# Moving the side work of a Strassen 1x1-convolution kernel to other steps of its jobs

**Trace summary.** The page is one execution under the profiler, slowest core; times in us unless marked ns, Lnnn a source line. Parts: engine busy times, 40 slices in busy tenths (PEclk is TensorE's granted clock), DMA queues, the critical chain, the costliest instruction groups (busy, mean ns, idle before and its releaser), DMA issues.

```text
span 2759.8 us, 26991 instructions
## 1 busy us (share of the span) xinstructions
PE 2439.1 (88%) x10256; PEld 2011.5 (73%) x10256; DVE 1763.4 (64%) x1945; ACT 1361.1 (49%) x1419; POOL 676.2 (25%) x427
## 2 busy tenths in 40 slices
PE   2765889899989999899998999899988999989995
PEld 2554777788777887777786887778877777777784
DVE  6554557665677648676576666677576764766654
ACT  3543533566237643565435662366534654346631
POOL 0212320334002530143203331034301442033320
PEclk6887999899999999999998999999999999998998
DMA  5536575666576565765656666665557656575633
GB/s 212 194 110 231 186 245 194 233 216 237 191 251 231 181 228 170 284 216 186 232 194 240 218 239 199 212 231 210 207 194 272 225 166 232 194 278 195 218 139 115
DMA packets 172209, 579.88 MB, mean 210 GB/s; under 512 B 24112, under 2 KB 32560, under 8 KB 138800
## 3 DMA queue, kind: packets, MB, share of 16 engines
q1 hardware_dynamic: 148080, 530.96, 55.1%
q10 hardware_dynamic: 24000, 47.19, 4.8%
HBM read 506.36 MB, written 71.75 MB: 209 GB/s over the span
## 4 chain that ended last, share of the span: by engine, by line
PE 42%; DVE 22%; DMA 13%; POOL 7%; issue 7%; ACT 7%; SPq 1%; POOLq 0%; ACTq 0%; DVEq 0%
PE products L616 14%; PE products L618 13%; PE products L619 13%; POOL sqsum L882 6%; DMA r_dram<-scal 5%; DMA xs<-in_x 5%; DVE a_lo L922 4%; ACT a_hi L683 3%; DVE grp L945 3%; DVE grp L978 3%; DVE grp L964 2%; DVE ystat L984 2%; ACT sq L673 2%; DVE grp L954 2%; DVE xs L1050 1%
## 5 line engine op out<-in xcount | busy, mean ns | idle before, releaser
L616 PE MATMUL products<-a_hi,wr 128*128 128x512 f32 x3168 | 1294.9, 409 | 35.3 <-DVE grp L978 29.7
L618 PE MATMUL products<-a_hi,wr 128*128 128x512 f32 x3168 | 1275.4, 403 | 0.0
L619 PE MATMUL products<-a_lo,wr 128*128 128x512 f32 x3168 | 1272.5, 402 | 0.0
L922 DVE TENSOR_TENSOR a_lo<-grp,a_hi 128x1536 fp32r<-128x1536 f32 x288 | 511.4, 1776 | 553.4 <-ACT a_hi L683 553.3
L616 PEld LDWEIGHTS products<-a_hi,wr 128*128 128x128 f32 x3168 | 624.9, 197 | 170.3 <-issue 41.6
L683 ACT ACTIVATE a_hi<-grp 128x1536 fp32r<-128x1536 f32 x288 | 426.4, 1481 | 627.2 <-PE products L619 451.9
L619 PEld LDWEIGHTS products<-a_lo,wr 128*128 128x128 f32 x3168 | 620.3, 196 | 136.0
L618 PEld LDWEIGHTS products<-a_hi,wr 128*128 128x128 f32 x3168 | 623.0, 197 | 128.0
L882 POOL TENSOR_TENSOR sqsum<-sqsum,sq 128x512 f32<-128x512 f32 x256 | 484.4, 1892 | 184.1 <-ACT sq L673 169.0
L690 ACT ACTIVATE grp<-grp,vec 128x512 f32<-128x512 f32 x384 | 282.7, 805 | 243.0 <-DVE grp L964 243.0
L660 ACT ACTIVATE grp<-products,vec 128x512 f32<-128x512 f32 x384 | 249.4, 685 | 181.5 <-PE products L619 181.5
(11 more groups left out here) (72 smaller groups left out, 767.2 us busy)
## 6 DMA issues: line engine op xcount, KB each, us to landing
wr<-w_dram SPq DMA_DIRECT2D x249, 1152.0 KB, 6.3
grp<-in_x SPq DMA_DIRECT2D x64, 768.0 KB, 8.8
grp<-in_x SPq DMA_DIRECT2D x32, 1536.0 KB, 11.1
out<-grp ACTq DMA_DIRECT2D x60, 768.0 KB, 7.2
xs<-in_x SPq DMA_DIRECT2D x84, 512.0 KB, 4.8
xs<-in_L_conv_W SPq DMA_DIRECT2D x44, 384.0 KB, 5.6
bc<-r_dram SPq DMA_DIRECT2D x64, 256.0 KB, 5.1
w_dram<-grp SPq DMA_DIRECT2D x33, 384.0 KB, 2.8
```

The costliest lines, as they stand in the source:

```text
L616: nc.tensor.matmul(acc, hi, a_hi[:, a, c, :], start=(fresh and c == 0), stop=False, skip_group_check=True)
L618: nc.tensor.matmul(acc, lo, a_hi[:, a, c, :], start=False, stop=False, skip_group_check=True)
L619: mm = nc.tensor.matmul(acc, hi, a_lo[:, a, c, :], start=False, stop=(c == HALF - 1), skip_group_check=True)
L922: nc.vector.tensor_tensor(a_lo[:, m % OPS], operand(n, j), a_hi[:, m % OPS].bitcast(F32), ALU.subtract) \
```

**Old kernel.**

| what | value |
|---|---|
| median of three runs | 2756.87 us |
| profiled execution / its span | 2761.58 us / 2759.8 us |
| PE (TensorE matmul) busy | 2439.1 us, 88% |
| DVE (VectorE) busy | 1763.4 us, 64% |
| ACT (ScalarE) busy | 1361.1 us, 49% |
| POOL (GpSimd) busy | 676.2 us, 25% |
| mean DMA rate | 210 GB/s |
| spacing of matmuls in the chain of waits, granted clock high / low | 0.23 / 0.43 us |
| first product starts, in the chain of waits | 59.24 us |
| head, in the chain: statistics of the second image; three block sums of W1 | 7.14 us; 3.82 us |
| end, in the chain: means to DRAM and back to all partitions | 1.43 us + 3.36 us |

**Reference program.**

```python
def reference(x, W1, b1, g1, beta1, W2, b2, g2, beta2, W3, b3, LW, Lb):   # x: (16, 768, 32, 32) f32
    h = conv1x1(group_norm(x, 32 groups), W1) + b1
    h = gelu(layernorm_c(h) * g1 + beta1)          # over the 768 channels of a pixel
    h = conv1x1(h, W2) + b2
    h = gelu(layernorm_c(h) * g2 + beta2)
    x = x + conv1x1(h, W3) + b3
    y = group_norm(x, 32 groups)
    gate = clip((mean_hw(y) @ LW.T + Lb) / 6 + 0.5, 0, 1)   # one number per image and channel
    return x + y * gate
```

**Change tried.**

- The small sums of image b's and a's output statistics (`gy`) use the PSUM bank `turn`, the others `small`; each kind has its own counters. TensorE does them after the first nine matmuls of a step (plane 1), not at its start. `gx` of image a and the `gy` sums are otherwise at the same steps or one later.
- The broadcast of the reciprocal roots is issued one step later (steps 3 and 4), and VectorE's `normalise` calls stand at steps 4, 4, 5, 6 in place of 3, 4, 5, 5; some high parts are made before the squares and copies, not after.
- Image a's statistics are taken in place from the x that is loaded anyway (`x_stats_here`); only image b's are read separately into `xs`, 6 reads a pair in place of 12. The x of the next image a is asked for two steps earlier.
- `squeeze` rows of LW go two at a time, at other steps and from other buffers; half of each gate application (`excite`) moves to other steps.
- In the making of W2 and W3, four staging buffers replace two, transposes alternate between two PSUM banks, block sums go to GpSimd, and the pieces are spread over jobs 0 and 1 by a table; the raw W2 is asked for after the four sums of W1's parts, not after all seven parts of W1. W3's halves go two a step.
- Head: x is loaded before W1, the statistics and the group sums of image 0 stand before W1's transposes, and the second image's statistics move into job 0. End: the means of the last image are spread by a diagonal matrix and two matmuls, not through DRAM.

Core of the diff (a line of "..." marks what is left out; `low_w1`, `low_piece`, `square`, `copy_out` and others keep their work):

```diff
-        found += [(2, ("ln0", n - 1)), (3, ("ln1", n - 1))]
+        found += [(2, 1, ("ln0", n - 1)), (3, 1, ("ln1", n - 1))]
     if r == 5:
         if q + 1 < PAIRS:
-            found += [(1, ("gx1", 2 * q + 2)), (2, ("gx2", 2 * q + 2))]
-        found += [(2, ("yg1", 2 * q)), (3, ("yg2", 2 * q))]
+            found += [(2, 1, ("gx1", 2 * q + 2)), (3, 1, ("gx2", 2 * q + 2))]
+        found += [(2, 1, ("yg1", 2 * q)), (3, 1, ("yg2", 2 * q))]
     if r == 0:
-        found += [(1, ("gx1", 2 * q + 1)), (2, ("gx2", 2 * q + 1))]
+        first = 1 if q > 0 else 5
+        found += [(first, 1, ("gx1", 2 * q + 1)), (first + 1, 1, ("gx2", 2 * q + 1))]
         if q > 0:
-            found += [(2, ("yg1", 2 * q - 1)), (3, ("yg2", 2 * q - 1))]
-    return sorted(found, key=lambda f: f[0])
+            found += [(2, 1, ("yg1", 2 * q - 1)), (3, 1, ("yg2", 2 * q - 1))]
+    return found
...
+W2_TURN = {(0, 6, 2): (0, 1), (0, 7, 1): (2, 3), (1, 3, 2): (4, 5), (1, 4, 1): (6, 7), (1, 5, 1): (8, 9),
+           (1, 6, 2): (10, 11)}
+W2_TAKE = {(0, 6): (0, 1), (0, 7): (2, 3), (1, 3): (4, 5), (1, 4): (6, 7), (1, 6): (8, 9, 10, 11)}
+W2_MAKE = {(0, 7): (0, 3), (1, 1): (3, 7), (1, 4): (7, 10), (1, 5): (10, 14), (1, 6): (14, 17), (1, 7): (17, 21)}
+W2_STORE = {(1, 1): 3, (1, 2): 7, (1, 5): 10, (1, 6): 14, (1, 7): 21}
...
-XS_LOAD = {("a", 0): (3, 6), ("a", 1): (3, 7), ("a", 2): (4, 2), ("a", 3): (4, 3), ("a", 4): (4, 4), ("a", 5): (4, 5),
-           ("b", 0): (4, 7), ("b", 1): (4, 7), ("b", 2): (4, 8), ("b", 3): (5, 1), ("b", 4): (5, 3), ("b", 5): (5, 4)}
-XS_ITEMS = list(XS_USE)
+XS_LOAD = {(4, 8): (0,), (5, 1): (1,), (5, 3): (2,), (5, 4): (3,), (5, 6): (4,), (5, 7): (5,)}
...
+                if t >= 2:
+                    sp.wait_ge(xstat_ready, 24 * (q + 1) + 12 + 2 * (t - 1))
                 elif q > 0:
                     sp.wait_ge(z_ready, 12 * q)
                 else:
-                    sp.wait_ge(piece_ready, N_W2)
-                sp.dma_start(xs[:, no % 2, :], x_v[2 * (q + 1) + (which == "b"), :, t, :]).then_inc(xs_loaded[no % 2], 16)
+                    wait_pieces(sp, N_W2 + N_W3 - 1)
+                sp.dma_start(xs_plane(t), x_v[2 * q + 3, :, t, :]).then_inc(xs_loaded[t % 2], 16)
...
-                    if n > 0 and fast(n - 1) and k in (2, 3):
-                        spread_rstd(n - 1, k - 2)
...
+                    if n > 1 and fast(n - 1) and k in (3, 4):
+                        spread_rstd(n - 1, k - 3)
...
-            spread_means(B - 1)
...
+            def gy_sum(im, second):
+                claim("turn", gy_read, 2 * im + 1 + second)
+                pe.wait_ge(yg_step, 2 * im + 1 + second)
+                src = gs[:, 1, 4:5] if second else gs[:, 1, 0:1]
+                nc.tensor.matmul(turn[:, 0:1], gmean[:], src, start=True, stop=True).then_inc(gy_made, 1)
...
-                for when, key in small_at(n):
-                    if when == k:
-                        do_small(n, key)
...
-                        turns(n, k, 1)
+                    for when, plane, (what, whose) in small_at(n):
+                        if when == k and plane == c:
+                            do_small(what, whose)
+                    if c > 0:
+                        turns(n, k, c)
...
+            gy_sum(B - 1, 0)
+            gy_sum(B - 1, 1)
+            pe.wait_ge(diag_ready, 1)
+            pe.wait_ge(x1_ready, 12 * plains(JOBS))
+            for a, b in ((0, TOK), (TOK, C)):
+                mm = nc.tensor.matmul(products[:].rearrange("p a b -> p (a b)")[:, a:b], ones[:], m_all[:, a:b],
+                                      start=True, stop=True, skip_group_check=True)
+            mm.then_inc(mean_made, 1)
...
                         if late:
                             copy_out(n - 1, 3)
+                        if r == 0 and q > 0:
+                            excite(2 * q - 2, 1)
+                        high(n, 2)
+                        if late:
                             square(n - 1, 3)
-                        high(n, 2)
+                        if n == 0:
+                            high_w1(2)
                     if k == 2:
...
+            def s_sums2(c):
+
+                pool.wait_ge(piece_ready, FAST * c + 3)
+                for no, (dst, a, b, op) in enumerate((("S1", "W21", "W22", ALU.add), ("S3", "W11", "W21", ALU.subtract),
+                                                      ("S2", "S1", "W11", ALU.subtract),
+                                                      ("S4", "W12", "S2", ALU.subtract))):
+                    wait(pool, s2_made, 4 * c + no)
+                    nc.gpsimd.tensor_tensor(w2_part[dst], w2_part[a], w2_part[b], op).then_inc(s2_made, 1)
...
-                    if late and k == 3:
-                        ln_var(n - 1, 1)
-                        normalise(n - 1, 0)
+                        if r == 0:
+                            gn_shift(2 * q + 1)
+                            gn_var(1, prev)
                     if k == 4:
+                        if late:
+                            normalise(n - 1, 0)
                         low(n, 5)
-                    if late and k == 4:
-                        normalise(n - 1, 1)
+                        if late:
+                            normalise(n - 1, 1)
+                        if r == 0:
+                            squeeze_input(prev)
                     if k == 5:
                         low(n, 6)
-                    if late and k == 5:
-                        normalise(n - 1, 2)
-                        normalise(n - 1, 3)
+                        if late:
+                            normalise(n - 1, 2)
                     if k == 6:
                         add(n, 1)
+                        if late:
+                            normalise(n - 1, 3)
...
+            def job_first():
+
+                n = 0
+                t_sum(n, 2)
+                low(n, 2)
+                x_stats_here(1, 0)
+                low_w1(2)
+                x_stats_here(1, 1)
+                t_sum(n, 3)
+                low_w1(3)
+                low(n, 3)
+                add(n, 0)
+                x_stats_here(1, 2)
+                low_w1(4)
+                t_sum(n, 4)
...
+                gn_shift(1)
+                add(n, 2)
+                low(1, 0)
+                low(1, 1)
+                t_sum(1, 1)
+                weights(0, 7)
...
+            for i in range(4):
+                x_stats_here(0, i)
+            gn_mean_x(0)
...
-            x_stats_here(0)
-            gn_mean_x(0)
-            low_w1(0)
             gn_spread(0, 0)
             gn_var(0, 0)
             gn_shift(0)
+            prep0(1)
+            prep0(2)
             low(0, 0)
+            prep0(3)
+            for tc in range(HALF):
+                centre1(tc)
+            low_w1(0)
+            for tc in range(HALF, T):
+                centre1(tc)
             low(0, 1)
             low_w1(1)
-            dve.wait_ge(wcent_ready, T)
-            s_sums(w1_part, s_made, 0, None)
-            t_sum(0, 1)
-            for j in range(2, W_SLOTS):
-                low_w1(j)
-            x_stats_here(1)
-            gn_mean_x(1)
-            for n in range(JOBS):
+            job_first()
...
+            means = m_all[:].rearrange("p (t j) -> p t j", t=T)
+            dve.wait_ge(xse_ready, B)
+            dve.wait_ge(z_ready, T * last)
+            nc.vector.tensor_tensor(means, ident[:].unsqueeze(1).to_broadcast([P, T, P]),
+                                    se[:, 0, :].unsqueeze(2).to_broadcast([P, T, P]), ALU.mult).then_inc(diag_ready, 1)
+            dve.wait_ge(mean_made, 1)
+            dve.wait_ge(end_loaded, 16)
+            spread = products[:].rearrange("p a b -> p (a b)")[:, 0:C].rearrange("p (t j) -> p t j", t=T)
             for r in range(T):
-                squeeze(last, r)
+                row = lw_all[:, r, :].rearrange("p (j t) -> p t j", t=T)
+                nc.vector.scalar_tensor_tensor(out=row, in0=row, scalar=1.0, in1=spread, op0=ALU.mult, op1=ALU.mult,
+                                               accum_out=se[:, 1, r:r + 1]).then_inc(z_ready, 1)
```

More of the change, by code:

```diff
@@ L267, in program @@
         m_loaded = sem("m_loaded")
-        stored = sem("stored")
+        end_stored = sem("end_stored")
+        pool_step = sem("pool_step")
+        stored = [sem(f"stored{h}") for h in range(2)]
         const_ready = sem("const_ready")
@@ L395, in store_w1 @@
                 sp.dma_start(w_dram[0, j], wr[:, j % W_SLOTS].bitcast(F32)).then_inc(w1_stored[j % W_SLOTS], 16)
[L397 to L404, removed]
-            def store_pieces(first, end):
-                for no in range(first, end):
-                    store_piece(no)
+            def store_pieces(first, end):
+                for n in range(first, end):
+                    sp.wait_ge(piece_ready, n + 1)
+                    if n < N_W2:
+                        dst = w_dram[1, ORDER.index(W2_PIECES[n % FAST]), :, :, n // FAST, :]
+                    else:
```

(104 more changed lines are left out.)

686 lines of the change are left out of this document (368 added, 318 removed).

**Forecast.** The prediction took TensorE to bound the kernel, idle mostly at small sums that VectorE releases late. Its terms, 105 + 35 + 11 + 3 = 154 us, taken from 2757 gave 2603, stated as 2610 us, range 2530 to 2690.

**Effect.** New time over old: 0.9114, so faster.

The changed kernel takes 2515.35 us (median of four runs, 2507.72 to 2517.11) against 2758.12 us before: a ratio of 0.9114, with an interval of 0.9093 to 0.9136.

A forecast was written before the change was run, and what follows sets the result against it.

The forecast's parts named there:

- The bound and the direction: Whole kernel: TensorE bounds it, busy for 323.18 of 345 us in the steady part; faster by over 0.2% with chance 0.93.
- nearly all: Steady part: nearly all of TensorE's idle time ends at a small sum that VectorE releases late.
- The sum for the steady part, 105 us: Steady part: waits of 121.4 us plus about 60 us for the clock; some 60% of the 180 us goes.
- The clock: Steady part: a gap costs more than its own length, half as much again, about 60 us in all.
- The idle time: Steady part: three waits add up to 121.4 us over 2220 us, most of them 2 to 3 us long.
- The first pair: First pair: more stages, two banks and an earlier read of raw W2 take away about 35 us.
- The reasons named for the steady part: Steady part: matmul cover, no queueing on one bank, and image a's statistics out of VectorE's order; 105 us together.
- Cover by nine matmuls: Steady part: every small sum gets nine more matmuls, about 2 us, of cover; no separate gain given.
- The second bank and the fewer reads of statistics: Steady part: sums stop queueing on one bank; image a's statistics reads and waits leave VectorE's order; no separate gain given.
- Head: Before the first product: 7.14 us of statistics and some 4 us of W1's block sums leave the path, 11 us.
- End: End of the kernel: 1.43 + 3.36 us through DRAM become two matmuls, 3 us gained.
- The way to the other side that was named: Fast jobs: late first operand, 2 us in each of 32; W2 chunks stall job 2 by 30 us; 2775 us; slower: 0.05.

**Why the time fell by more than was forecast.**

**The main cause.** TensorE used to come to each small sum (per-pixel or group sums, a few tiny matmuls whose result VectorE reads) at the very start of a step, before VectorE had read the one before or made its input, and it did nothing meanwhile; after such gaps the chain of waits also shows its matmuls 0.43 us apart in place of 0.23. The change puts the sums behind nine matmuls and moves what hangs on them as well: VectorE's read ahead of its other work, the broadcast of the reciprocal roots and `normalise` a step later, `gelu` last. With only that done to the kernel before, it took 2600.25 us against 2753.55 beside it (ratio 0.9446, against 0.9114 for the whole change: 5.54 of 8.86 points, 63% of the gain), and its pairs 2 to 8 fell from 2257.5 to 2109.4 us, 148.1 of the 165.3 us that the whole change gains there. Of the rest, 69 us lie ahead of pair 2, where it was tested only in part.

**The bound and the direction: right; "nearly all": too much.** The forecast said that TensorE bounds the kernel and that nearly all its idle time in the steady part ends at small sums that VectorE releases late. Those waits are 118.9 of 149.6 us in pairs 2 to 8. Idle time in pairs 2 to 8 went from 149.6 to 54.3 us, and the time followed.

**The sum for the steady part, 105 us: the step that failed.** It took 121.4 us of waits, added half as much for the clock, about 60 us, and let some 60% of the 180 us go (which would be 108, not 105). The steady part gained 165.3 us. The forecast's terms add up to 154 us of gain, cut to 147 without a reason; the traces show 245. Of these 91 us, 60 are missing in the steady part, 28 in the first pair and 7 in the head, and the end was 5 too high.
- The clock. In pairs 2 to 8 the same 8873 matmuls were busy for 2107.9 us at a granted clock of 0.94 and for 2037.9 us at 0.99: 70.0 us gained, where the forecast's share was 36. Each microsecond of idle time that went took 0.73 us of slow matmuls with it (70.0 beside 95.3), not half a microsecond; with the sums and what hangs on them moved alone it was 0.81 (66.3 beside 81.8). The Trainium skill (TensorE: Matmul & The Clock Gate, What's actually happening) says that the array's clock is set by how busy TensorE has been of late; the trace agrees: 0.94 with 149.6 us of idle time, 0.99 with 54.3.
- The idle time. 95.3 us went, 64% of 149.6. The share was right, but three kinds of wait were counted and a fourth left out: 25.6 us for the additions of the layer-3 output, where VectorE stood 12.92 us for a plane of statistics queued behind a 3 MB read. In the kernel before with only the sums and what hangs on them moved, SyncE comes to that read earlier, as the broadcast no longer stands ahead of it (5.6 us ahead of the plain job's step 2, in place of 6.8 us behind it), and both steps concerned fell to 6.12 us (from 10.46 and 8.39) with the reads of statistics left as they were.
- The first pair. The forecast gave it 35 us for the making of the weights and nothing, without a reason, for its own small sums. It gained 63.4: 47.8 in the three jobs that make weights and 15.6 in the other three, and these 15.6 came too with only the sums and what hangs on them moved. With two staging buffers put back in place of four it lost 19.6 of the 63.4 again. The earlier read of the raw W2, the two PSUM banks of the transposes and the spreading over steps were not tried alone.

**The reasons named for the steady part: right in one, not the cause in two.** Cover by nine matmuls does work, but not alone: it gave 0.9828, and TensorE then waited 29.2 us for VectorE's additions, since VectorE stood at `normalise` for a broadcast that now came later. Putting broadcast and `normalise` back in the changed kernel cost 59 us; there a store of the roots stood 12.3 us behind a 3 MB read that the changed kernel issues ahead of it, and VectorE stood at `normalise` with the addition behind it. The second bank and the fewer reads of statistics were each forecast to help, and most of the gain comes without them: with neither, a middle pair took 301.6 us, with both and the rest 299.1 (323.8 before). The changed schedule does need the bank, as it puts two kinds of sums into one step in three places; taken away there it cost 89 us. The schedule before does so in two places and pays 33.7 us for the shared bank in pairs 2 to 8, no less with the sums and what hangs on them moved. The changed kernel is rid of that wait but has one of 23.9 us for another read in the same step, so little of it shows in the time. The bank was not added alone to the kernel before.

**Head: right way, too small.** 11 us were forecast for statistics and block sums leaving the path; the first product starts 18.0 us earlier (59.1 to 41.1 us). x is now loaded first, its statistics run ahead of W1's transposes, and the second image's group sums stand in steps 5 and 6 of job 0, not ahead of its products. The start of the first product says little by itself: with the small sums alone moved it came at 34.9 us, but the first pair grew by 16.9 us. Head and first pair together went from 472.7 to 391.3 us, 81.4 us where 46 were forecast; with the sums and what hangs on them moved alone they went to 460.1.

**End: wrong.** The forecast was 3 us of gain from two matmuls in place of the way through DRAM; the end is 1.9 us longer. The spread gained 0.8 us, and the six products with rows of LW, now from PSUM and strided, lost 3.2 (1.49 against 0.95 us each).

**The way to the other side that was named** had late broadcasts and the held W2 chunks eat the gains. The W2 chunks did stall TensorE, for 14.4 us once, where 30 were named; the later broadcast and `normalise` were no loss but part of the remedy.

**What to carry to other kernels.**

When an in-order engine that bounds the kernel waits for small results of another, move the request later within work that is already there, and move what depends on it too; the first move alone turned much of one wait into another here (0.9828 alone, 0.9446 together). Price such a gap above its length where it costs the clock too; here it was 1.7 to 1.8 times (165.3 us for 95.3 us of idle time, 148.1 for 81.8). Look at a large read as something that delays the small transfers issued right behind it on the same queue, and at every wait in an issuing queue as something that delays the large reads.

**What was not expected of the hardware.**

- In the kernel before, a 2 KB store issued right behind 3.5 MB of reads on the same queue took 11.7 us until the issue that waits for it could follow (1349.15 to 1360.80 us); it took 2.2 us where the 3 MB among them had gone out 13 us earlier. The Trainium skill (DMA: Bandwidth & Descriptors, Queues, rings and completion order) says that a DMA engine takes the descriptors of a ring in their order; the trace agrees, with 11.7 us right behind the reads and 2.2 otherwise.
- At the end of the kernel the same VectorE product of 128x768 with a running sum took 0.95 us with both inputs in SBUF and in order, and 1.49 us with one in PSUM and the other at a stride of six; which of the two does it was not tried. Elsewhere in the kernel before the first form also took up to 2.05 us, which was not followed.
- Four f32 instructions of two broadcasts by matmul, 768 columns in all, took 2.93 us (2491.39 to 2494.33), after a stretch of idle time.
